# Early stores of scaled columns, feed-forward products on 128 rows and filler products in a vision layer on eight cores

## What was changed

The stores: for groups 1 to 3 the columns outside 128 to 191 are stored as soon as the group is scaled, and the 64 columns left once their results are added. The products: `w_feat`, `b2_rows`, `w3_rows` and `featT` get 128 partitions in place of 64 and 32, of which the added ones are zero. The fillers: nine products of constants (128x128, f32) at step 1 on TensorE, in three places, and `keep_busy(7)` in place of `keep_busy(4)`.

```diff
-    STORES = G + 3
+    STORES = 3 * G + 1
...
-        b2_rows = sb("b2_rows", [KF, RW], F32R)
-        w3_rows = sb("w3_rows", [BLK, 3, RW])
+        b2_rows = sb("b2_rows", [P, RW], F32R)
+        w3_rows = sb("w3_rows", [P, 3, RW])
         wf_sb = sb("wf_sb", [KF, 8, P])
-        w_feat = sb("w_feat", [KF, 8, P], F32R)
+        w_feat = sb("w_feat", [P, 8, P], F32R)
...
-        featT = sb("featT", [KF, SLOTS], F32R)
+        featT = sb("featT", [P, SLOTS], F32R)
...
             def store(g, cols):
                 sp.dma_start(rows_of(g)[:, :, cols], o_sb[:, h_index(g, 0):h_index(g, TPG), cols]).then_inc(o_stored, 16)
 
+            for g in range(1, G):
+
+                sp.wait_ge(o_scaled, g)
+                store(g, slice(0, OUT_LO))
+                store(g, slice(RES_END, D))
             sp.wait_ge(o_done, 1)
-            store(1, slice(0, D))
             sp.dma_start(out[:, 0, :], o_sb[0:BATCH, TPG, :]).then_inc(o_stored, 16)
-            store(2, slice(0, D))
-            sp.wait_ge(o_done, 2)
-            store(3, slice(0, D))
+            store(1, slice(OUT_LO, RES_END))
+            store(2, slice(OUT_LO, RES_END))
             sp.wait_ge(o_scaled, G)
             sp.wait_ge(last_scaled, 1)
             store(G, slice(0, OUT_LO))
             store(G, slice(RES_END, D))
+            sp.wait_ge(o_done, 2)
+            store(3, slice(OUT_LO, RES_END))
             sp.wait_ge(o_done, MAIN)
             store(G, slice(OUT_LO, RES_END))
...
-                a.copy(featT[:, :], ps_c(n)[0:KF, P:P + SLOTS]).then_inc(gather_copied, 1)
+                a.copy(featT[0:KF, :], ps_c(n)[0:KF, P:P + SLOTS]).then_inc(gather_copied, 1)
...
             v.memset(mean_ones[:, :], 1.0 / D).then_inc(ones_ready, 1)
+            for tile in (w_feat, b2_rows, featT):
+                ins = v.memset(tile[KF:P].bitcast(F32), 0.0)
+            ins.then_inc(pads_zeroed, 1)
...
+            def fill(i, n):
+
+                pe_.wait_ge(h_added, i - 1)
+                for _ in range(n):
+                    t.matmul(ps_h[i % 2][:, 0:P], mean_ones[:, :], mean_ones[:, :], start=True, stop=True)
...
-                t.matmul(ps_w3(n), featT[0:BLK, :].bitcast(F32), w3_rows[:, :, :].rearrange("p o r -> p (o r)"),
+                t.matmul(ps_w3(n), featT[:, :].bitcast(F32), w3_rows[:, :, :].rearrange("p o r -> p (o r)"),
                          start=True, stop=True).then_inc(w3_ready, 1)
...
+                    pe_.wait_ge(pads_zeroed, 1)
...
                 elif s == 1:
                     gather_group(1)
                     turn_selection(1, 1, 0)
+                    fill(h_index(e, 0), 2)
                     scan(e)
+                    fill(h_index(e, 0), 4)
                     hidden(e, 0)
                     for c in range(TPG):
                         embed(e + 1, c)
+                    fill(h_index(e, 1), 3)
                     count(g)
                     hidden(e, 1)
                     hidden(e, 2)
...
                     layer2(2)
                     count(g)
-                    keep_busy(4)
+                    keep_busy(7)
```

More of the change, by code:

```diff
@@ L285, in vit_layer @@
         o_stored, o_restored = sem("o_stored"), sem("o_restored")
-        last_scaled = sem("last_scaled")
+        last_scaled, pads_zeroed = sem("last_scaled"), sem("pads_zeroed")
         block = ctx.enter_context(nc.Block())
@@ L445, in _ @@
             pool.wait_ge(wf_split, 1)
[L447 to L450, removed]
+            r = slice(0, KF)
+            g_.tensor_copy(b2_rows[r, 0:P], w_feat[r, 5, :].bitcast(F32))
+            g_.memset(b2_rows[r, GE + 1:RW].bitcast(F32), 0.0)
+            g_.tensor_copy(b2_rows[r, GE:GE + 1], k_sb[0:KF, C_ONE:C_END])
+            g_.tensor_tensor(b2_rows[r, P:GE], w_feat[r, 7, 0:BLK].bitcast(F32), w_feat[r, 7, BLK:2 * BLK].bitcast(F32), ALU.add
                              ).then_inc(b2_ready, 1)
@@ L556, in _ @@
             act.wait_ge(ld_wf, 16)
-            a.copy(w_feat[:, :, :], wf_sb[:, :, :]).then_inc(wf_hi, 1)
+            a.copy(w_feat[0:KF, :, :], wf_sb[:, :, :]).then_inc(wf_hi, 1)
             for s in range(G + 1):
```

## What the kernel has to compute

```python
h = emb + pe;  h = concat([cls_tok, h])                  # (16, 1025, 512)
# scan layer on layernorm(h)
Bu = einsum('btd,nd->btn', x, B)
h_out = cumsum(Bu * inv_decay_t) * decay_t
h = h + einsum('btn,dn->btd', h_out, C)
# feed-forward on x = layernorm(h)
m_add = mark & (x[..., OP_ADD] > 0.5)
m_sub = mark & ~(x[..., OP_ADD] > 0.5) & (x[..., OP_SUB] > 0.5)
y = where(m_add, pipeline(x_ge, Wa, ba), where(m_sub, pipeline(x_ge, Ws, bs), x_ge))   # 3 layers of 160
out = x
out[..., 128:144] += 2 * one_hot(clip(round(y[..., 0, 100]), 0, 15)) * active
out[..., 144:160] += 2 * one_hot(clip(round(y[..., 1, 100]), 0, 15)) * active
out[..., 160]     += (round(y[..., 1, 101]) > 0.5) * active
h = h + out
```

## The kernel as it stood

| what | value |
|---|---|
| time, median of 3 runs | 92.84 us (92.66 to 94.11) |
| profiled execution, its own time | 91.7 us |
| span of its slowest core (core 1), and of all | 89.8 us, 86.1 to 89.8 |
| mean granted TensorE clock of core 1, and of all | 0.916, 0.916 to 0.971 |
| busy on core 1: TensorE, VectorE, ScalarE, GpSimd | 81%, 71%, 44%, 31% |
| HBM read, written by core 1 | 7.49 MB, 4.20 MB |

### Its profile

The page is one execution under the profiler, slowest core; times in us unless marked ns, Lnnn a source line. Parts: engine busy times, 40 slices in busy tenths (PEclk is TensorE's granted clock), DMA queues, the critical chain, the costliest instruction groups (busy, mean ns, idle before and its releaser), DMA issues.

```text
span 89.8 us, 1407 instructions; the slowest of 8 cores (86.1 to 89.8 us)
## 1 busy us (share of the span) xinstructions
PE 73.1 (81%) x378; PEld 54.0 (60%) x378; DVE 63.9 (71%) x298; ACT 39.9 (44%) x91; POOL 28.1 (31%) x60
## 2 busy tenths in 40 slices
PE   5959959999999999797387999999988997994100
PEld 5859949998674895652364763755545774763000
DVE  0619997688678999999816999759995696925200
ACT  5120874100029462796045793877807860350000
POOL 5056000076007538569800528005280040000000
PEclk9999999999999999999755699999999858999955
DMA  1969999899999970001000000000008992019970
GB/s 31 160 112 246 376 360 237 124 154 274 234 279 367 216 168 5 1 0 4 0 7 0 0 4 0 0 0 4 0 0 276 289 303 78 0 51 362 313 221 6
DMA packets 10348, 11.82 MB, mean 132 GB/s; under 512 B 4638, under 2 KB 6430, under 8 KB 10336
## 3 DMA queue, kind: packets, MB, share of 16 engines
q1 hardware_dynamic: 10336, 11.69, 49.3%
HBM read 7.49 MB, written 4.20 MB: 130 GB/s over the span
## 4 chain that ended last, share of the span: by engine, by line
SPq 44%; PE 28%; issue 9%; DVE 9%; ACT 3%; DMA 3%; DVEq 1%
SPq L367 7%; PE bank L1159 6%; SPq L340 5%; SPq L366 5%; PE bank L1234 4%; SPq L380 4%; SPq L378 4%; SPq L337 3%; SPq L372 3%; PE bank L1211 3%; PE bank L1158 3%; DMA w_rows<-in_ffn 3%; SPq L331 3%; PE bank L1225 2%; PE bank L1186 2%
## 5 line engine op out<-in xcount | busy, mean ns | idle before, releaser
L1159 PE MATMUL bank<-wc_sb,stateT 128*128 128x512 f32 x32 | 17.2, 621 | 0.0
L512 ACT ACTIVATE o_sb<-h,h_sum 128x512 f32<-128x512 f32 x17 | 12.1, 715 | 2.0 <-DVE h L793 2.0
L520 ACT ACTIVATE o_sb<-h,out_bias,out_scale 128x512 f32<-128x512 f32 x15 | 11.0, 803 | 4.4 <-POOL out_bias L459 4.4
L793 DVE SCALAR_TENSOR_TENSOR h<-bank,pe_sb 128x512 f32<-128x512 f32 x16 | 10.9, 683 | 1.6 <-PE bank L1159 1.4
L1158 PE MATMUL bank<-w_x,xT 128*128 128x512 f32 x16 | 9.6, 597 | 1.3 <-DVE stateT L782 0.8
L475 POOL TENSOR_SCALAR sel<-k_sb,slot_of 128x128 fp32r<-128x128 f32 x13 | 7.8, 612 | 6.0 <-DVE slot_of L873 6.0
L1127 PE MATMUL bank<-BW,peT 128*128 128x160 f32 x64 | 9.6, 301 | 0.0
L1127 PEld LDWEIGHTS bank<-BW,peT 128*128 128x128 f32 x64 | 9.1, 193 | 0.5 <-issue 0.5
L431 POOL TENSOR_SCALAR xT<-xr 128x512 fp32r<-128x512 f32 x3 | 4.5, 1488 | 12.6 <-DMA xr<-in_x_rep 12.6
L1141 PE MATMUL bank<-pe_u,k_sb 128*128 128x160 f32 x32 | 7.3, 333 | 1.2 <-DVE r_x L678 0.9
L1141 PEld LDWEIGHTS bank<-pe_u,k_sb 128*128 128x128 f32 x32 | 5.4, 204 | 4.0 <-issue 2.7
(11 more groups left out here) (154 smaller groups left out, 157.6 us busy)
## 6 DMA issues: line engine op xcount, KB each, us to landing
out<-o_sb SPq DMA_DIRECT2D x3, 1024.0 KB
peT<-in_peT SPq DMA_DIRECT2D x4, 512.0 KB, 10.9
pe_sb<-in_pe SPq DMA_DIRECT2D x4, 512.0 KB, 15.8
out<-o_sb SPq DMA_DIRECT2D x1, 640.0 KB
xr<-in_x_rep SPq DMA_DIRECT2D x2, 256.0 KB, 9.1
wc_sb<-in_wc SPq DMA_DIRECT2D x1, 512.0 KB, 8.5
xr<-in_x_rep SPq DMA_DIRECT2D x1, 512.0 KB, 16.5
BW<-in_bw SPq DMA_DIRECT2D x1, 320.0 KB, 4.3
```

The source lines that it names most:

```text
L512: a.activation(o_sb[:, i, :], h1[:, i, :], ACT.Square, bias=h_sum[:, i:i + 1], scale=-float(D), accum_out=h_sq[:, i:i + 1]).then_inc(h_squ ...
L520: ins = a.activation(o_sb[:, i, :], h1[:, i, :], ACT.Identity, bias=out_bias[:, i:i + 1], scale=out_scale[:, i:i + 1])
L793: v.scalar_tensor_tensor(h1[:, i, :], ps_h[i % 2][:, :], 1.0, base, ALU.mult, ALU.add, accum_out=h_sum[:, i:i + 1]).then_inc(h_added, 1)
L1159: t.matmul(ps_h[i % 2][:, :], stateT[:, g % 2, c * P:(c + 1) * P], CT, start=False, stop=True).then_inc(h_ready, 1)
```

## Forecast, written ahead of the run

The prediction took a TensorE-VectorE chain through the groups and the stores behind it as the bound: 92.84 - 1.5 (stores) - 0.5 (clock) + 0.3 (fillers) = 91.1 us, put at 90.9 for possible extra clock, range 89.3 to 92.9.

## Measured

The edit saved 2.8% of the run time.

The changed kernel takes 90.05 us (median of 4 runs, 89.78 to 90.17) against 92.75 us before: ratio 0.972, 95% interval 0.966 to 0.978. The prediction was 90.9 us in a range of 89.3 to 92.9. The profiled execution took 89.78 us; its slowest core, core 3, has a span of 87.9 us, and all lie between 84.2 and 87.9 us with granted clocks of 0.952 to 0.987.

The account below looks back on a forecast made before the run.

Parts of the forecast that it names:

- The stores: Behind the last add: only 128 KB remain to store, so traffic ends near 85.6 instead of 87.1 us, 1.5 us on every core.
- The forecast's path: Through the groups: a chain between TensorE and VectorE, then the stores behind it, whose saving of 1.5 us is on the path.
- The full rows: TensorE's layer-two products: if full rows keep the clock up, the halves save about 1.5 us, VectorE lets 1.0 through, 0.5 counted.
- The clock: Near 72.8 us four layer-two products took 1.36 us against 0.74 at 79.53; half of 1.0 us counted, 0.5 us.
- The fillers: TensorE's added products ahead of the scan, in its wait and before the count: a cost of 0.3 us in all.
- worst case: Fillers at a clock staying low around 48 us cost 2.5 us in all, giving 93.8 us; slower by over 2% 0.13.
- TensorE's lag on the slowest core: Before the count, where TensorE is behind, three fillers add up to 0.64 us.
- The strongest way to the other side: Clock stays low around 48 us whatever is filled; fillers cost 2.5 us, time 93.8 us; slower by over 2% 0.13.

## Afterwards

### Why the prediction was right, and which step of it missed

The change makes the kernel faster by 2.7 us (92.75 to 90.05 us, ratio 0.972, interval 0.966 to 0.978) through three parts. Early stores shorten the end behind the last result: from the last add of results to the end of the span, 5.92 us became 4.59 us. Full rows let TensorE's products of the feed-forward part overlap: 1.0 us between the adds at full clock. Fillers keep the granted clock up, so that this gain isn't lost again. With the stores late again the kernel took 91.19 us (ratio 0.980, 0.974 to 0.986), with 64 and 32 rows again 91.17 us (0.979, 0.968 to 0.991): 1.1 us each in the medians, 0.7 us each by the ratios, and as these intervals touch that of the whole change, the size of each part rests on the traces. The fillers are priced by two kernels with full rows and late stores that differ in nothing else: 0.980 with them and 0.999 (0.994 to 1.004) without, 1.8 us. Without any added filler the otherwise changed kernel scattered from 89.3 to 92.7 us, median 91.19 us. The forecast of 90.9 us (89.3 to 92.9) held, but its sum lacked the 1.0 us of the rows at full clock. It also charged 0.3 us for fillers that cost nothing, and did not have the first gather, which came 0.6 us later than before. That the number came within 0.9 us is in part luck, since the last of these works against the other two.

**The stores** (forecast: 1.5 us on every core, since behind the last result only 128 KB are left). Right, in the traffic and in size. From the last add of results to the end of the span the mean of the cores went from 5.92 to 4.59 us, 1.3 us; in four other kernels with the early stores it took 4.4 us, which is the 1.5 us. The DMA view of core 6 over 6 us from its last add on, GB/s in slices of 0.15 us, before the change (add at 82.31 us) and after (81.49 us):

```profile
GB/s 232 241 306 295 316 300 239 246 271 299 265 299 307 316 324 316 341 329 329 297 314 174 80 27 15 0 0 0 5 7 5 0 0 0 0 0 0 0 0 55
```

```profile
GB/s 0 0 0 0 0 0 135 229 215 312 75 55 0 0 0 0 0 3 14 0 0 0 0 0 0 0 0 0 0 0 0 109 0 0 55 0 0 0 0 0
```

After the change nearly all data of the last store go from 0.9 to 1.8 us behind the add; before, data went until 3.6 us. SyncE left its wait for the stores 3.6 us behind the add (5.4 us before), both times 1.8 us behind those data, and that part smaller stores don't bring forward. The Trainium skill, "DMA: Bandwidth & Descriptors", section "Anatomy of one DMA — SWDGE (gpsimd) path", puts most of the fixed cost of a transfer issued by GpSimd on the wait for the receipt of its write. The stores here are issued by SyncE; the trace agrees in kind, with these 1.8 us.

The forecast's path is not the whole end, though. VectorE waits for no store, and yet its last instruction, behind a branch, starts 4.7 us behind the add on this core after the change and 5.4 us before; on five of the eight cores it comes 0.5 to 1.2 us later than the end of SyncE's wait. In between instructions are loaded: the first packet of the instruction queue q8 began 1.3 to 2.0 us behind the last add on all 40 cores with early stores and 2.4 to 4.0 us on the 24 with late ones, and on all 64 the packet of q14 beside it ended 0.8 to 1.6 us ahead of VectorE's last instruction. So late stores seem to hold up this load too; that VectorE waits for it is inferred from the order of events, and no run tests it.

**The full rows** (forecast: if they keep the clock up, half a microsecond is counted for it). This is the step that failed: rows were priced through the clock alone. Their first effect is at full clock, on every core that keeps it: 0.47 us from the first to the second add (12.01 to 11.54 us) and 0.55 us from the second to the third (4.38 to 3.83 us), 1.0 us that the sum lacked. With 64 and 32 rows put back alone, cores at full clock had 12.00 and 4.39 us again; no core at full clock kept the shorter times. A product of 64 or 32 rows takes no longer by itself, but it does not overlap with a 128-row product ahead of it and behind it: half of layer 2 took 1.29 us with a 64-row bias product in it and 0.93 us with a 128-row one. The Trainium skill, "TensorEngine Tiling (Array Packing)", Key Properties, says that a change of tiling mode drains TensorE. By that rule each step between 64 and 128 rows costs; the traces agree, with 0.37 us from the start of the 128-row products to that of the bias product instead of 0.17 us. The gap stood in the timeline of the kernel before and could have been read ahead of the change: at full clock the bias product there starts 0.37 us behind the two products ahead of it (70.53 to 70.90 us on core 6), and the halves of layer 2 repeat every 1.28 us, where they take 0.93 us with full rows.

**The clock** (forecast: 0.5 us, as not every core falls). The size was right, 0.6 us in the mean over the cores, and the reason was only half right. Full rows without the fillers did not keep it: they left the kernel at 92.54 us, ratio 0.999, with six of eight cores at half the clock ahead of the last pass, while TensorE's rest ahead of its last fillers was 1.33 us where it had been 0.33 us. Over the full-row kernels, none of 24 cores fell between the first and the last add with seven products at the end of step 3, and 12 of 24 with four: six in the kernel just named, five in the changed kernel without fillers, and one in the changed kernel with four products there but the nine at step 1. With all fillers but 64 and 32 rows, 4 of 8 fell, and before the change 5 of 8. So neither full rows alone nor fillers alone kept it. The mean granted clock over all cores and all executions that the ratios use points the same way: 0.935 before (11 executions), 0.946 with full rows alone (8), 0.966 with the fillers added (6), and 0.974 on the changed kernel (3) against 0.957 with 64 and 32 rows (3). Whether full rows themselves help the clock, or only the different rests that they leave, was not separated.

**The fillers** (forecast: a cost of 0.3 us; worst case 2.5 us). They cost nothing that shows: from the first gather to the first add a core at full clock took 21.87 us before and 21.89 us after. TensorE has room there (busy 3.61 of the 5 us from 62 us on, core 5, where VectorE is busy for all 5); that VectorE sets the whole stretch was not tested. The forecast took TensorE's lag on the slowest core, one whose clock had fallen, for the rule. The strongest way to the other side, a clock that stays low behind the wait for the weights whatever is filled, did happen on one core of the changed kernel, from 45.3 to 48.7 us (22.67 us instead of 21.89 us), as it had on one core before, from 44.0 to 50.8 us and at 22.67 us too; the six fillers that ran there at half clock added nothing that shows. Cutting the nine fillers at step 1 alone gave 90.07 us, cutting seven to four alone 90.20 us, both not to be told from 90.05 us, and both cuts together 91.19 us. Whether either group alone is really enough, and why, is open: one profiled execution of eight cores for each kernel does not settle what is chance.

One thing more is seen but was not isolated: in the 40 cores of the kernels with early stores TensorE waited 1.3 us in the mean ahead of the first gather (mostly for the last feed-forward weights), in the 24 with late stores 0.7 us. The first stores are issued 0.7 us behind the last of those loads on seven of eight cores, and that load's issue lies 2.85 us ahead of the gather in the mean of the 29 cores with early stores that waited for it (up to 4.0 us), against 2.48 us on 15 such cores with late ones (up to 3.2 us). So the early stores seem to give back some of their gain by slowing these loads; a kernel that holds the first store until the weights have landed was not tried.

### What to carry to other kernels

Look at the rows of the array in the timeline, and not only at a product's own time: here a small product of 64 rows between 128-row ones cost its neighbours' overlap (1.29 us for half a layer instead of 0.93 us), and the added zero rows made no product longer. After shortening one engine's work, look for the rest that this leaves ahead of the next burst, for on TensorE it can cost the clock and with it all that was gained; judge it over all cores, not the slowest alone. Output that is final early should leave early, so that behind the last result only what depends on it is stored. Check which engine really ends last, as a wait for stores need not be it.

### What was not expected of the hardware

- A 32-row product of 486 columns in f32 (two instructions) took 1.08 us and the same with 128 rows 1.03 us; the next product began 1.01 us behind its start with 32 rows and 0.87 us with 128.
- The granted clock fell from 1.00 to 0.50 on cores where TensorE's rests just ahead were 1.33 and 0.76 us with four 512-column products between them, and stayed at 1.00 on others with the same rests. In one kernel six of eight fell, in another with the same products around that place one of eight.
- A full-clock interval of some 12 us repeats to about 0.02 us over cores and kernels (11.53 to 11.56 us on all 36 cores that had full rows and did not fall), so that a change of 0.1 us in it can be read from one profile of eight cores, while the times of one kernel can lie 2.7 us apart (90.13 to 92.78 us with the stores put back).
- The packet of the instruction queue q8 behind the last add began 1.3 to 2.0 us later on the 40 cores with little store traffic left, and 2.4 to 4.0 us later on the 24 with much.
